# Expert routing dealt out between the row maxima of an attention and mixture-of-experts kernel

**Trace summary.** How to read it: one execution, slowest core, us unless ns; L and a number is a source line. 1 busy time by engine, 2 the same in 40 slices (tenths; PEclk the granted TensorE clock), 3 DMA queues, 4 the chain that set the end, 5 groups by cost and what they waited for, 6 DMA issues and landing times.

```text
span 1029.7 us, 22771 instructions
## 1 busy us (share of the span) xinstructions
PE 940.8 (91%) x7517; PEld 606.3 (59%) x7517; DVE 669.4 (65%) x2898; ACT 621.1 (60%) x1434; POOL 498.4 (48%) x548
## 2 busy tenths in 40 slices
PE   4967788999999989999999999899899999999993
PEld 4853234555555479988999988445454444454441
DVE  7857767888888842222222222789898989897851
ACT  2413236777777754444444444678787778787772
POOL 6842015777777312222222221536765766667555
PEclk9999998999999999999999999899999999999896
DMA  8684302434343637667777774623332323333111
GB/s 249 228 321 177 113 23 88 138 112 139 118 128 116 194 101 230 230 215 229 227 228 232 220 227 153 198 74 94 100 105 85 100 87 107 100 88 101 53 32 36
DMA packets 95476, 149.20 MB, mean 145 GB/s; under 512 B 11968, under 2 KB 57216, under 8 KB 95360
## 3 DMA queue, kind: packets, MB, share of 16 engines
q1 hardware_dynamic: 74640, 79.62, 25.1%
q0 software_dynamic: 20720, 68.13, 20.6%
HBM read 93.97 MB, written 52.69 MB: 142 GB/s over the span
## 4 chain that ended last, share of the span: by engine, by line
PE 64%; DVE 12%; DMA 7%; ACT 6%; issue 5%; SPq 3%; POOL 2%; POOLq 0%; DVEq 0%; ACTq 0%
PE ps L580 12%; PE ps L494 11%; PE ps L532 11%; PE ps L484 10%; PE ps L559 7%; PE ps L548 5%; DVE masked L957 5%; DMA xg<-xs 3%; ACT fz L731 2%; ACT pp L697 2%; PE ps L599 2%; PE ps L474 2%; PE ps L590 1%; DMA qs<-qd 1%; SPq L329 1%
## 5 line engine op out<-in xcount | busy, mean ns | idle before, releaser
L957 DVE CUSTOM_DVE_ANT_0 masked<-later,ps 128x128 bf16<-128x128 f32 (+3 forms) x1024 | 441.8, 482 | 85.2 <-PE ps L532 80.1
L697 ACT ACTIVATE pp<-ps 128x512 f32<-128x512 f32 (+1 forms) x768 | 366.7, 530 | 183.4 <-PE ps L559 175.0
L532 PE MATMUL ps<-kt,qs 32*128 32x384 f32 (+3 forms) x1024 | 231.8, 423 | 35.0 <-DVE nm L957 27.5
L548 PE MATMUL ps<-qs,kt 32*128 32x128 f32 (+3 forms) x1024 | 245.6, 402 | 14.4 <-ACT pp L697 13.2
L532 PEld LDWEIGHTS ps<-kt,qs 32*128 32x128 f32 x1024 | 117.0, 197 | 213.5 <-DVE nm L957 142.0
L683 ACT ACTIVATE hb<-ps,wt 128x256 f32<-128x256 f32 x284 | 121.7, 474 | 143.3 <-PE ps L484 143.2
L580 PE MATMUL ps<-pp,vv 128*32 128x512 f32 (+3 forms) x2048 | 204.4, 475 | 0.0
L1070 POOL DMA_INDIRECT wt<-in_wpk_dram,widx x71 | 67.1, 945 | 212.4 <-DVE yo L931 211.4
L1063 POOL DMA_INDIRECT xs<-xr,slots x128 | 124.4, 972 | 82.5 <-DVEq L901 45.4
L548 PEld LDWEIGHTS ps<-qs,kt 32*128 32x128 f32 x1024 | 128.9, 193 | 27.2 <-ACT pp L697 19.4
L1086 POOL DMA_INDIRECT gy<-xs,slots x128 | 123.9, 968 | 35.4 <-issue 33.8
(11 more groups left out here) (122 smaller groups left out, 933.5 us busy)
## 6 DMA issues: line engine op xcount, KB each, us to landing
qs<-qd SPq DMA_DIRECT2D x64, 256.0 KB
xs<-zt POOLq DMA_DIRECT2D x16, 568.0 KB, 7.2
xg<-xs SPq DMA_DIRECT2D x71, 128.0 KB, 2.2
xs<-yo SPq DMA_DIRECT2D x71, 128.0 KB, 1.7
xr<-in_L_attn_x_dram SPq DMA_DIRECT2D x32, 256.0 KB, 5.1
xhl<-xt SPq DMA_DIRECT2D x16, 512.0 KB, 3.2
xa<-xhl SPq DMA_DIRECT2D x16, 512.0 KB
qd<-qh SPq DMA_DIRECT2D x32, 256.0 KB
```

The lines of the kernel that those rows point to most:

```text
L532: t = pe.matmul(ps[:, bank, first:first + cols], qs[r, n_mx % 4, bass.ts(i, P)], kt[r, kb, 0:cols], start=(first == 0), stop=True, skip_gr ...
L548: pe.matmul(ps[:, bank, first:first + T - i * P], kt[r, kb, bass.ts(i, P)], qs[r, n_ex % 4, i * P:T], start=(first == 0), stop=False, skip ...
L697: act.activation(pp[:, g, PP_AT[c]:PP_AT[c] + cols], ps[:, PS_EX + w % RING, 0:cols], ACT.Exp, scale=SCALE)\
L957: r = dve.tensor_tensor_reduce(out=masked[:, w % RING, part], in0=later[:, T - (i + 1) * P:T], in1=ps[:, PS_MX + w % RING, part], scale=-1 ...
```

**Starting point.**

| | before |
|---|---|
| median of 3 runs | 1037.03 us (1033.67 to 1040.33) |
| the profiled execution: its time, its span | 1031.66 us, 1029.7 us |
| PE, PEld busy | 940.8, 606.3 us |
| DVE, ACT, POOL busy | 669.4, 621.1, 498.4 us |
| chain that ended last | PE 64%, DVE 12%, DMA 7%, ACT 6%, issue 5% |

**Reference program.**

```python
xn = layernorm(x)
# attention
latent = xn @ Wc_down
q = (latent @ Wq_up).reshape(B, T, 16, 8)
k, v = split(latent @ Wkv_up)                      # 8 + 8, shared by all heads
att = softmax(causal(einsum('bthd,bsd->bhts', q, k) / sqrt(8)))
a = einsum('bhts,bsd->bthd', att, v).reshape(B, T, 128) @ Wc_proj
# experts
w = softmax(xn @ Wg + bg)                          # 8 logits per token
top_w, top_idx = top_k(w, 2)
top_w = top_w / (top_w.sum(-1) + 1e-8)
f = sum_e cw[:, e] * (gelu(xn @ W1[e] + b1[e]) @ W2[e] + b2[e])
out = x + a + layernorm(f) * gamma + beta
```

**Patch.** The sums of the logits go from VectorE to two GpSimd instructions. The choice of the first expert uses that the largest logit less the maximum is 0; some passes are dropped. The counts come expert by expert, and one scan gives the prefix sums of all experts, where six shifted additions gave them for each. The parts of the routing become pieces of one to five instructions, called after single units `w` of the steps 4 to 9 (the first two before step 4). `FFN_AT` comes out as 32 where it was 33, the scatters start in step 10 where it was 9, and a batch's rows are collected every 13/6 steps from step 33, where it was every 7/3 from step 34; the last batch begins at step 65, where it was 69.

```diff
-ROUTE_AT = {LAG["mx"] + k: k for k in range(6)}
-PX_AT = (LAG["mx"] + 3, LAG["mx"] + 4)
-SC_FROM = LAG["mx"] + 5
+ROUTE_FROM = LAG["mx"] - 1
+PX_AT = (ROUTE_FROM + 3, ROUTE_FROM + 4)
+SC_FROM = ROUTE_FROM + 7
 SC_TILES = 3
-FFN_AT = SC_FROM + -(-NT // SC_TILES) + 2
-MOE_AT = tuple(FFN_AT + 1 + (b * 7) // 3 for b in range(NB))
+def sc_step(n):
+    return SC_FROM + max(n - 1, 0) // SC_TILES
+FFN_AT = sc_step(NT - 1) + 2
+MOE_AT = tuple(FFN_AT + 1 + (b * 13) // 6 for b in range(NB))
...
 # TensorE, counts(k)
-                pe.matmul(misc, cst[:, which:which + P], sel[:, :, :].rearrange("p t e -> p (t e)"), start=True, stop=True)\
+                pe.matmul(misc.rearrange("p (e t) -> p e t", e=E), cst[:, which:which + P], sel[:, :, :].rearrange("p t e -> p e t"),
+                          start=True, stop=True)\
...
 # VectorE
-            def route(part):
...
-                    dve.tensor_copy(held(0), misc.rearrange("p (t e) -> p e t", e=E)).then_inc(s["pxr"], 1)
-                    dve.wait_ge(s["pxr"], 1)
-                    for k in range(6):
-                        then(dve.tensor_tensor(held((k + 1) % 2), held(k % 2), held(k % 2, 1 << k), ALU.add))
+            def route(u, w):
+                r = u - ROUTE_FROM
+                if (r, w) == (0, 3):
+                    dve.wait_ge(s["lg"], 1)
                     then(dve.tensor_reduce(rmx[:, :], lg[:, :, :], AX_X, ALU.max))
+                    dve.tensor_tensor(lg[:, :, :], lg[:, :, :], each(rmx[:, :]), ALU.subtract).then_inc(s["lt"], 1)
+                if (r, w) == (0, 9):
...
+                if (r, w) == (3, 3):
                     dve.tensor_tensor(sel[:, :, :], o1[:, :, :], o2[:, :, :], ALU.add).then_inc(s["sel"], 1)
+                if (r, w) == (3, 9):
...
+                if (r, w) == (4, 1):
                     dve.wait_ge(s["px_ps"], 1)
+                    dve.tensor_tensor_scan(through, unit[:, :], misc, 0.0, ALU.mult, ALU.add).then_inc(s["pxr"], 1)
+                if (r, w) == (4, 5):
...
@@ VectorE, in reduce() of step(u)
                         r.then_inc(s["mx"], 1)
+                        route(u, w)
@@ VectorE, main loop
+            route(ROUTE_FROM, 3)
+            route(ROUTE_FROM, 9)
             for u in range(LAG["mx"], STEPS):
                 if u == FFN_AT:
                     experts()
                 step(u)
-                if u in ROUTE_AT:
-                    route(ROUTE_AT[u])
@@ GpSimd, ahead of its steps
+            pool.tensor_tensor(lg[:, :, :], lv[:, :, 1, 0:E], lv[:, :, 0, 0:E], ALU.add).then_inc(s["lg0"], 1)
+            pool.wait_ge(s["lg0"], 1)
+            pool.wait_ge(ld["bg"], 16)
+            pool.tensor_tensor(lg[:, :, :], lg[:, :, :], bgr[:, :].rearrange("p (t e) -> p t e", t=1).to_broadcast([P, NT, E]),
+                               ALU.add).then_inc(s["lg"], 1)
```

More of the change, by code:

```diff
@@ L106 @@
 SC_DMAS = 16 * 2 * TT
-PAD = NT // 2
 LAG = dict(xa=0, q=1, kv=2, qd=2, ql=3, mx=4, m=5, ex=6, pvl=7, pvT=7, yT=11, c=12)
@@ L218, in build @@
         sel = R("sel", [P, NT, E])
-        cnt = R("cnt", [P, 2, E, PAD + NT])
+        cum = R("cum", [P, 1 + E * NT])
+        unit = R("unit", [P, E * NT])
         rmx = R("rmx", [P, NT])
@@ L222, in build @@
         rk = R("rk", [P, NT])
-        tb8 = R("tb8", [P, 3, E])
+        tb8 = R("tb8", [P, 5, E])
         tb128 = R("tb128", [P, E * NFULL])
@@ L265, in build @@
                  "vz", "vone", "zt", "cz", "v",
-                 "stat", "mv", "veps", "rstd", "xn", "xT_ps", "xh", "xc", "xl", "lg_ps", "lv", "lt", "rexp", "sq", "sel",
+                 "stat", "mv", "veps", "rstd", "xn", "xT_ps", "xh", "xc", "xl", "lg_ps", "lv", "lg0", "lg", "lt", "rexp", "sq", "sel",
                  "px_ps", "pxr", "slots", "plan", "gate",
@@ L394, in step @@
                 for b in range(NB):
-                    if u == max(NJ * b + LAG["c"] - 2, SC_FROM + (TT * (b + 1) - 1) // SC_TILES + 1) and NJ * b + LAG["c"] - 2 < FFN_AT \
+                    if u == max(NJ * b + LAG["c"] - 2, sc_step(TT * (b + 1) - 1) + 1) and NJ * b + LAG["c"] - 2 < FFN_AT \
                             or u == FFN_AT and NJ * b + LAG["c"] - 2 >= FFN_AT:
@@ L779, in _ @@
                 step(u)
-                if ROUTE_AT.get(u) == 0:
+                if u == ROUTE_FROM:
                     act.wait_ge(s["lt"], 1)
-                    act.activation(wr[:, :, :], wr[:, :, :], ACT.Exp).then_inc(s["rexp"], 1)
+                    act.activation(wr[:, :, :], lg[:, :, :], ACT.Exp).then_inc(s["rexp"], 1)
         @block.vector
@@ L791, in _ @@
             dve.wait_ge(s["later"], 1)
-            dve.memset(cnt[:, :, :, 0:PAD], 0.0).then_inc(s["cz"], 1)
+            dve.memset(cum[:, 0:1], 0.0)
+            dve.memset(unit[:, :], 1.0).then_inc(s["cz"], 1)
             dve.wait_ge(s["cz"], 1)
@@ L843, in _ @@
             rank = all_t(cst[:, C_FIRST:C_FIRST + E])
[L844 to L853, removed]
@@ L855, in route @@
-            def route(part):
[L857 to L861, removed]
-                    then(dve.tensor_reduce(rmx[:, :], lg[:, :, :], AX_X, ALU.max))
-                    dve.tensor_tensor(wr[:, :, :], lg[:, :, :], each(rmx[:, :]), ALU.subtract).then_inc(s["lt"], 1)
-                if part == 1:
+            by_e = lambda a: a.rearrange("p (e t) -> p e t", e=E)
@@ new lines, in _ @@
+            by_t = lambda a: a.rearrange("p (e t) -> p t e", e=E)
+            behind, through = cum[:, 0:E * NT], cum[:, 1:1 + E * NT]
+            rows_of, blocks, ends, start, shift = (tb8[:, i, :] for i in range(5))
+            def route(u, w):
+                r = u - ROUTE_FROM
+                if (r, w) == (0, 3):
+                    dve.wait_ge(s["lg"], 1)
+                    then(dve.tensor_reduce(rmx[:, :], lg[:, :, :], AX_X, ALU.max))
+                    dve.tensor_tensor(lg[:, :, :], lg[:, :, :], each(rmx[:, :]), ALU.subtract).then_inc(s["lt"], 1)
+                if (r, w) == (0, 9):
+                    dve.wait_ge(s["lt"], 1)
+                    then(dve.scalar_tensor_tensor(out=o1[:, :, :], in0=lg[:, :, :], scalar=0.0, in1=rank,
+                                                  op0=ALU.is_equal, op1=ALU.mult))
+                    then(dve.tensor_reduce(rk[:, :], o1[:, :, :], AX_X, ALU.max))
+                if (r, w) == (1, 3):
+                    then(dve.tensor_tensor(o1[:, :, :], o1[:, :, :], each(rk[:, :]), ALU.is_equal))
@@ L865, in route @@
                     dve.wait_ge(s["rexp"], 1)
                     then(dve.tensor_reduce(rss[:, :], wr[:, :, :], AX_X, ALU.add))
-                    pick(o1[:, :, :], gate[:, 0, :])
-                if part == 2:
+                if (r, w) == (1, 9):
                     then(dve.scalar_tensor_tensor(out=wr[:, :, :], in0=o1[:, :, :], scalar=-2.0, in1=wr[:, :, :],
                                                   op0=ALU.mult, op1=ALU.add))
-                    pick(o2[:, :, :], gate[:, 1, :])
-                    dve.tensor_tensor(sel[:, :, :], o1[:, :, :], o2[:, :, :], ALU.add).then_inc(s["sel"], 1)
@@ L873, in route @@
-                if part == 3:
+                    then(dve.tensor_reduce(gate[:, 1, :], wr[:, :, :], AX_X, ALU.max))
+                if (r, w) == (2, 3):
+                    then(dve.tensor_tensor(o2[:, :, :], wr[:, :, :], each(gate[:, 1, :]), ALU.is_equal))
+                    then(dve.tensor_tensor(o2[:, :, :], o2[:, :, :], rank, ALU.mult))
+                if (r, w) == (2, 9):
+                    then(dve.tensor_reduce(rk[:, :], o2[:, :, :], AX_X, ALU.max))
+                    then(dve.tensor_tensor(o2[:, :, :], o2[:, :, :], each(rk[:, :]), ALU.is_equal))
@@ new lines, in route @@
+                if (r, w) == (3, 3):
+                    dve.tensor_tensor(sel[:, :, :], o1[:, :, :], o2[:, :, :], ALU.add).then_inc(s["sel"], 1)
+                if (r, w) == (3, 9):
+                    then(dve.scalar_tensor_tensor(out=rss[:, :], in0=rss[:, :], scalar=EPS_GATE, in1=gate[:, 1, :],
+                                                  op0=ALU.mult, op1=ALU.add))
+                    then(dve.tensor_scalar(rss[:, :], rss[:, :], 1.0, None, ALU.add))
+                    then(dve.reciprocal(gate[:, 0, :], rss[:, :]))
+                    then(dve.tensor_tensor(gate[:, 1, :], gate[:, 1, :], gate[:, 0, :], ALU.mult))
+                    dve.sem_inc(s["gate"], 1)
@@ L879, in route @@
-                    total = cnt[:, 0, :, PAD + NT - 1:PAD + NT]
+                    one = lambda a: a.rearrange("p (e a) -> p e a", a=1)
+                    then(dve.tensor_tensor(one(rows_of), by_e(through)[:, :, NT - 1:NT], by_e(behind)[:, :, 0:1], ALU.subtract))
                     full = tb128[:, :].rearrange("p (e m) -> p e m", e=E)
-                    then(dve.tensor_tensor(full, total.to_broadcast([P, E, NFULL]), over(cst[:, C_EDGE:C_EDGE + NFULL], 1, E),
-                                           ALU.is_gt))
+                    then(dve.tensor_tensor(full, over(rows_of, 0, NFULL), over(cst[:, C_EDGE:C_EDGE + NFULL], 1, E), ALU.is_gt))
```

(18 more changed lines are left out.)

**Outcome.** New time over old: 0.970, so faster.

| | before | after |
|---|---|---|
| median | 1035.35 us (4 runs) | 1005.75 us (4 runs, 999.1 to 1008.78) |
| ratio, 95% interval | | 0.970, 0.9662 to 0.9738 |
| the profiled execution: its time, its span | 1031.66, 1029.7 us | 999.1, 997.2 us |
| DVE, POOL busy | 669.4, 498.4 us | 660.6, 502.5 us |

The account below looks back on a forecast made before the run. VectorE was taken to set the pace where the routing is worked out. 1037 - 27 (routing) - 11 (end) + 5 (batch moved back under attention) = 1004 us, 8 times in 10 between 990 and 1022.

Parts of the forecast that it names:

- The sum: Whole kernel: 1037 us, less 27 for the routing, less 11 at the end, plus 5 for collecting: 1004 us.
- The routing: Six attention steps holding the routing, paced by VectorE: 69 to 72 us where they took 98.6, a gain of 27.
- the 1 us on top: In each of six routing steps, about 1 us beyond VectorE's 7.5 + 3, since TensorE won't at once run smoothly.
- The mechanism of the routing: Between steps' maxima: routing lumps on VectorE make TensorE wait, 5.08 us once; three banks of scores hide short pieces better.
- The end: After attention: the last collection closes before attention is done, leaving the last projection and store, near 1018 us: 11 us off.
- The denser collecting: Late steps: the batch moved back under attention costs some 4 to 5 us of VectorE and ScalarE there.
- the feared wait for late rows: 36 late steps: GpSimd late, ScalarE and VectorE wait over 1 us each; with the routing gain halved, about 1050 us.

**Why the prediction was right in its sum, and wrong in some of its terms.**

**What made the kernel faster.** Three things, of about equal size. Collecting the experts' rows earlier, alone, took the old kernel from 1036.2 to 1024.2 us; with the late collecting put back alone, the changed kernel took 1019.4 us instead of 1005.8. The shorter routing, still in one lump per step, with the experts and the collecting one step earlier, brought it to 1015.5 or 1017.0 us in two measurements. Dealing the same instructions out between the maxima brought it from 1015.5 to 1003.2 us on the same chip, 12.3 us. As each ratio is known to about half a per cent, 5 us, the three shares are rough. That the first and the last are there is outside the intervals. The middle one is not quite: on the same chip the ratio to the old kernel was 0.9849 to 0.9933 ahead of it and 0.9745 to 0.9857 behind it, and its parts were not tried one by one.

**The sum: 1004 us forecast, 1005.8 measured.** The routing gave 11 us less than forecast; the end gave 4 us more, and the steps beside the collecting came out 9 us better in the profiled execution, which was the fastest of four. So the sum came out partly by luck.

**The routing: 27 us forecast, 16 found.** For each of the six steps of attention that hold the routing (5 to 10), the prediction had 7.5 us of maxima and 3 of routing on VectorE, and 1 us on top because TensorE would not run smoothly at once: 69 to 72 us. VectorE's work was right: it was busy 61 us in these steps, 10.2 a step. But they took 76.3 us, 12.7 a step, so that the 1 us on top is the term that was mis-sized; it measured 2.5. Most of the excess lies in steps 8 and 9, where VectorE had 10.83 and 10.98 us of work and the steps lasted 15.80 and 14.30, with TensorE busy 13.87 and 14.29 us at a granted clock of 0.72 and 0.59, so that part of each ran at the 1.2 GHz level. Step 9 shows what that costs: in four traces with the same routing instructions, and VectorE busy 10.9 to 11.0 us in each, it took 11.6, 11.8, 12.4 and 14.3 us at a granted clock of 0.99, 0.98, 0.78 and 0.59. The rows of the first two, from the kernels with the sums on VectorE and with the late collecting:

```profile
132.90:144.50 11.60, 9.96 (x92) 5.11 (x92) 10.91 (x43) 7.16 (x16) 2.48 (x2) 0.99 0.23 71
```

```profile
133.40:145.20 11.80, 10.16 (x92) 5.22 (x92) 10.95 (x43) 7.17 (x16) 2.49 (x2) 0.98 0.23 70
```

The columns are the same as above: what was busy, then the granted clock. What makes the clock fall there was not tried. The second part of the miss was left out of the sum: the maxima of step 4 ended at 81.2 us, not at 75.1. Four passes of the routing now run ahead of them and four between them. The four between take 2.9 us. With the two sums of the logits back on VectorE the maxima began only 1.2 us sooner, so GpSimd's sums are the lesser part; and the prologue of the changed kernel's profiled execution was 1.0 us later, by ScalarE's last copy of the logits. 22.3 us less in six steps, less 6.1, is 16.2.

**The mechanism of the routing held.** The forecast was that lumps of routing on VectorE stop TensorE, which has three banks of scores, and that short pieces hide. TensorE's waits for maxima in steps 5 to 10 fell from 21.1 to 5.4 us, the longest from 5.1 to 1.3. That is most of the 22.3 us; in all, TensorE's idle time there fell by 15.4 us, from 22.5 to 7.1. The other 7 us are TensorE's busy time, which fell from 76.2 to 69.2 us for the same steps of attention. The prediction had no term for that: in steps 6 to 8 of the old kernel each score product of 512 columns took 0.79 us, and in step 7 of the changed kernel 0.49 or 0.50. That the placing counts, and not only the work, is shown: with the same instructions in lumps VectorE was as busy (11.0 us in step 9, in both), and steps 5 to 10 took 84.3 us instead of 74.4. About half of these 10 us is TensorE's idle time and half its busy time, so stops and slower products come together; that the stops bring on the slower products was not tried. The Trainium skill says in Perfetto Trace Analysis, section Optimizing Scalar/DVE Operations, that where ScalarE or VectorE is not saturated but causes bubbles on other engines, breaking up instructions may let work finish sooner. Here groups of instructions were broken up, not single ones; for groups the runs agree, with 12.3 us.

**The end: 11 us forecast, 14.7 found.** The forecast was that the last batch closes before attention is done, so that the last projection and its store are the end. So it is: GpSimd closes at 982.1 us, the last products of probabilities end at 989.0, the store goes out at 994.5. From these products to the end the time fell from 19.5 to 8.2 us, 11.3: that term was right. With the rows collected as late as before it was 21.1 us in the changed kernel, as the last projection waits 6.92 us behind ScalarE's weights for the last batch and GpSimd's closing comes last. The other 3.4 us lie ahead, between the last maxima and the end of the last products of probabilities: 21.3 us before, 17.9 after. The old kernel with the denser collecting alone, whose last batch begins one step later than in the changed kernel, kept 21.7 us there and gained 11.3 behind it. Which of the other changes brings the 3.4 us was not tried.

**The denser collecting: 5 us of cost forecast, none seen.** Steps 34 to 67, in which the rows are collected, took 339.8 us before and 336.1 after. In all traces the time of these steps goes from 336.1 to 346.7 us: 336.1, 344.2 and 342.4 with the denser collecting and dealt pieces, 345.8 with the old collecting in the changed kernel, 338.6 with the denser collecting in the old kernel. Programs that are the same in these steps differ by 8 us, more than the term. So the cost is not shown to be zero; it is too small to be seen, and the feared wait for late rows didn't come: ScalarE waited 3.5 us for them in these steps, 5.8 before. What makes these steps vary was not tried; the granted clock goes with them, from 0.96 at 336.1 us to 0.92 at 346.7.

**What to carry to other kernels.**

When a lump of work on one engine stops another through a short ring of buffers, ask first how long a piece the ring can hide, and deal the work out in pieces that are shorter; here this was worth about as much as making the work shorter. Look at the end of the program by itself: a stage that runs beside another is free only as long as both last, and moving its last batch forward by three steps, alone, gained 12 us. And if a sum comes out right, check its terms, and the spread of the execution they are read from: a miss of 11 us one way and misses of 9 and 4 us the other cancelled here.

**What the runs showed of the hardware.**

A granted clock of 1.00 doesn't say that a product runs at its best. In step 8 of the kernel before, the column shows 1.00, the level of 2.4 GHz, yet a score product of 512 columns took 0.79 us, where later it took 0.49. Busy times of that step:

```profile
118.80:140.60 21.80, 16.11 (x83) 6.52 (x83) 14.86 (x50) 6.46 (x14) 0.00 (x0) 1.00 0.05 13
```

Timeline of TensorE in that step and later:

```profile
132.05 0.79 PE L532 MATMUL ps<-kt,qs 32*128 32x512 f32 x1
...
344.06 0.49 PE L532 MATMUL ps<-kt,qs 32*128 32x512 f32 x1
```

In the changed kernel the same product took 0.79 us where the column shows 0.50, the level of 1.2 GHz (134 to 142 us), and 0.49 or 0.50 us where it shows 1.00 (105.5 to 112 us); in its step 6 the column shows 1.00, and the product took 0.79 us. The page TensorE: Matmul & The Clock Gate of the Trainium skill, section Seeing it yourself, warns that the records of the clock gate have been seen to be unreliable on trn2. The rows above agree; so it is worth reading the durations of equal products beside the column.

With the two sums of the logits on VectorE, its first addition (65.00 to 65.69 us) took 0.69 us. GpSimd's own addition, begun beside it at 65.05, took 1.76 us instead of 1.25, and VectorE's second 1.62 instead of 0.69. The second began at 65.73, GpSimd's ended at 66.81, and VectorE's ended 0.54 us behind that. SBUF — State Buffer of the Trainium skill, section SBUF: two separate sides, says that a VectorE operation with two inputs in SBUF and a GpSimd operation that reads SBUF take a port pair in turns, one blocked until the other is through. The three rows fit that, at a price of 0.9 us on VectorE and 0.5 on GpSimd.
